# Scattering whole token rows into expert pages, loading expert tiles plainly and weighting them there

## The chip, the cores and the metric

The kernel runs on one core of a Trainium2 chip. The core has five engines, each with an instruction stream of its own that is taken in order: TensorE (PE, matrix products and transposes into PSUM), VectorE (DVE, elementwise work and reductions), ScalarE (ACT, activation functions with a scale and a bias), GpSimd (POOL, here powers and indirect DMAs) and SyncE (SP, here plain DMAs). Engines wait for each other by semaphores. The metric is the device time of one execution in microseconds, the median of several runs.

## The reference, cut to what matters

Two layers, each wrapped in layer norms and a residual. The first is a Mamba-like scan over 4 sequences of 1024 tokens with a width of 256. The second is a mixture of 64 experts (hidden width 176, six choices for each token) with a shared expert. The change touches the second layer alone:

```python
h1 = x + layernorm(scan_layer(layernorm(x)))         # 4096 tokens x 256
xm = layernorm(h1)
probs = softmax(xm @ gate_w.T)                        # 64 experts
topk_w, topk_idx = top_k(probs, 6)
topk_w = topk_w / sum(topk_w)
h = silu(einsum('th,eih->tei', xm, experts_w1))       # needed for the chosen six
y = einsum('tei,ehi->teh', h, experts_w2)
routed = sum over the six choices of topk_w * y
g, u = split(xm @ shared_gate_up.T)
out = h1 + layernorm(routed + (silu(g) * u) @ shared_down.T)
```

## The kernel before, in words

The program runs through six stages, one after the other, with a barrier of all engines between them. All synchronisation is written by hand: every engine's order of work is the order of the code, and a semaphore counts up at each step. Stages with a loop take their semaphores from `loop_semaphores` (L59), which raises each of them by a constant on VectorE at entry (L67) and clears each at the end (L73): 62 names in `scan`, 62 in `route`, 13 in `experts`.

- `prepare` loads weights and first inputs, and works out the decays of the scan. It also writes the table `places` blank in DRAM (16 DMAs).
- `scan` loops over 32 tiles of 128 positions. SyncE loads each tile's input two tiles ahead, into two buffers.
- `route` goes through 8 groups of 4 tiles of 128 tokens: two layer norms, the shared expert, the router's logits, the six best experts, and for each choice its place in the list of its expert. The normed tokens go to DRAM (`xm_rows`). For each group POOL issues 24 indirect DMAs (`scatter_group`, L1264), one for each tile and choice, each of which writes 128 token numbers of 4 bytes into `places`. The two `pow` of the next group's norms (L1100) stand on POOL ahead of the first scatter and behind the twelfth. VectorE waits for them at L960.
- `tables` reads the counts of the experts, and makes from them the list of expert tiles: a tile is 128 places of one expert. POOL gathers the tiles' token numbers, TensorE transposes them, and VectorE writes `rows` (which token a place holds) and `to_rows` (where its result goes).
- `experts` goes through the tiles in rounds of four; here there are 57 rounds, 228 tiles. POOL gathers the 128 token rows of a tile (L1454), TensorE transposes them (L1484), multiplies by the expert's first weights (L1496), transposes the hidden values (L1506) and multiplies by the second (L1514). ACT takes tanh (L1583), moves the turned hidden values out of PSUM (L1588) and scales the result (L1600). VectorE moves the turned tokens (L1552), finishes silu (L1557), and copies the tile's indices (L1542, L1547). POOL scatters the 128 result rows of 1 KB into `y_rows` (L1460), at 8 slots for each token. SyncE loads the expert weights (L1435 to L1440) by a register that it reads from a table. The engines work on different tiles at a time: while TensorE multiplies down tile n, ACT takes tanh of tile n+2 and POOL gathers tile n+7.
- `combine` loads the six result rows of each token, a tile of 128 tokens by one DMA (768 KB), and VectorE adds them up with their weights, starting from the shared expert's result (L1650, six operations of 256 columns for each tile). Then come the layer norm (ACT applies it, L1694) and the residual (L1675).

The order of ACT and of VectorE inside a round of `experts`, which the change rewrites:

```python
# VectorE, tile n                    # ACT, tile n
keep_xT(n + 3)                       tanh(n + 2)
rows(n + 3 + WIDE)                   keep_hT(n + 1)
silu(n + 2)                          wait y(n), y_scattered
targets(n)                           ys = 0.5 * ps_y
```

Of the kernel before, what the change touches and what calls it, by code (L numbers as in the profile page):

```python
# [5 lines left out]
F32 = mybir.dt.float32  # L6
# [69 lines left out]
def prepare(nc, once, c, src, res, kept, x_tiles, places, xm_rows):  # L76
# [12 lines left out]
    names = ("early_loaded late_loaded later_loaded cleared blanked w_dt_scaled a_exp weights_scaled "  # L89
# [3 lines left out]
    with ExitStack() as ctx:  # L93
# [24 lines left out]
        @block.sync  # L118
        def _(sp):
            def load(g):  # L120
                if g >= X:
                    sp.wait_ge(s["normed"], g - X + 1)
                sp.dma_start(xin[:, g % X], group(x_tiles, g)).then_inc(x_loaded[g % X], 16)

            for g in range(X):
                load(g)
            for name in late:
                sp.dma_start(c[name][:], src[name]).then_inc(s["late_loaded"], 16)
            for g in range(X, NG):
# [3 lines left out]
            parts_of_places = places.rearrange("(a p r) o -> a p (r o)", p=128, r=BLANK)  # L133
            sp.wait_ge(s["cleared"], 1)
            sp.wait_ge(s["later_loaded"], 16 * len(later))
            for part in parts_of_places:
                sp.dma_start(part, c["blank"][:]).then_inc(s["blanked"], 16)
            sp.dma_start(xm_rows[B * T:B * T + 128, :], kept["zero"][:]).then_inc(s["blanked"], 16)
            sp.wait_ge(s["late_loaded"], 16 * len(late))
            sp.wait_ge(s["blanked"], 16 * (NE * REGION // (128 * BLANK) + 1))  # L140
# [91 lines left out]
        def _(pool):  # L232
# [9 lines left out]
            nc.gpsimd.memset(kept["zero"][:], 0.0).then_inc(s["cleared"], 1)  # L242
# [132 lines left out]
def scan(nc, c, res, kept, x_tiles):  # L375
# [9 lines left out]
             "y_scaled y_both y_gated y_sq out_done ms_eps rms xl attn x_loaded0 x_loaded1 pool_passed")  # L385
    with loop_semaphores(nc, names) as s, ExitStack() as ctx:
# [50 lines left out]
        def _(sp):  # L437
            with sp.Fori(0, NT // 2) as it:
                for q in range(2):
                    n = 2 * it + q  # L440
                    sp.wait_ge(s["xl"], done(n, 2))
                    sp.dma_start(xin[:, q], x_tiles[:, bass.ds(n, 1), :].rearrange("p a b -> p (a b)")).then_inc(s[f"x_loaded{q}"], 16)

# [427 lines left out]
def route(nc, once, c, tok, x_tiles, xm_rows, places):  # L871

    names = ("x_loaded0 x_loaded1 a_stats a_mean_var a_var a_rstd a_nbias a_norm x2 b_stats b_mean_var b_var b_rstd "
             "b_nbias xm turned xm_turned logits top_max exps inv_sum probs top8 top_idx top_f top_sum top_inv "
             "weights scatters_done sel0 sel1 sel2 sel3 sel4 sel5 pos_done pos_kept slots_f slots xm_stored0 xm_stored1 dve_passed pool_passed "
             "gu0 gu1 gu2 gate_tanh0 gate_tanh1 gate_tanh2 silu0 silu1 silu2 h0 h1 h2 down down_kept before0 run0 run1 run2 run3")
    with loop_semaphores(nc, names) as s, ExitStack() as ctx:
        def sb(name, shape, dt=F32):
            return ctx.enter_context(nc.sbuf_tensor(name, shape, dt))
        xin = sb("p3_x", [128, 2, GT, H])
        an = sb("p3_an", [128, 2, GT, H])  # L890
        xm = sb("p3_xm", [128, 2, GT, H])
        xmT = sb("p3_xmT", [128, 2, KH, GT * TILE])
        st = sb("p3_st", [128, 2, 2, GT, 6])
        mv = sb("p3_mv", [128, 2, 2, GT, 2])
        small = sb("p3_small", [128, 2, 12, GT])
# [3 lines left out]
        idf = sb("p3_idf", [128, 2, GT, 8])  # L899
# [4 lines left out]
        junk = sb("p3_junk", [128, 2, GT * TOPK, NE], mybir.dt.bfloat16)  # L904
        slot_f = sb("p3_slotf", [128, 2, GT, TOPK])
        slot, own, scattered = tok["scatter_to"], tok["own"], tok["scattered"]
# [3 lines left out]
        turn, rt, gbank, ubank, cnt = banks[0:2], banks[2], banks[3:5], banks[5:7], banks[7]  # L910
        blocks = [(b, min(128, SI - 128 * b)) for b in range(SB)]

        cleared = once("route_cleared")
        with nc.Block() as block:
            @block.vector
            def _(dve):
                nc.vector.memset(runs[:], 0.0).then_inc(cleared, 1)
                dve.wait_ge(cleared, 1)

        block = ctx.enter_context(nc.Block())  # L920

        def tile_of(a, n):
            return a[:, bass.ds(n, 1), :].rearrange("p a b -> p (a b)")

        def group_of(a, n):
            return a[:, bass.ds(n * GT, GT), :]

        @block.sync
        def _(sp):
            with sp.Fori(0, NG // 2) as it:  # L930
                for q in range(2):
                    n = 2 * it + q
                    sp.wait_ge(s["x2"], done(n, 2))
                    sp.dma_start(xin[:, q], group_of(x_tiles, n)).then_inc(s[f"x_loaded{q}"], 16)
                for q in range(2):
                    n = 2 * it + q
                    sp.wait_ge(s["xm"], done(n))
                    sp.dma_start(xm_rows[bass.ds(n * GT * TILE, GT * TILE), :].rearrange("(t p) h -> p t h", p=128), xm[:, q])\
                        .then_inc(s[f"xm_stored{q}"], 16)
            for q in range(2):  # L940
                sp.wait_ge(s[f"xm_stored{q}"], 16 * (NG // 2) + LEAD)

        @block.vector
        def _(dve):
            def variance(n, q, w, src, a_stats, a_mean_var, a_var):

                for t in range(GT):
                    last = nc.vector.bn_stats(st[:, q, w, t, :], tile_of(src, n * GT + t))
                last.then_inc(s[a_stats], 1)
                wait_alone(dve, s[a_stats], done(n), s["dve_passed"])  # L950
                for t in range(GT):
                    last = nc.vector.bn_aggr(mv[:, q, w, t, :], st[:, q, w, t, :])
                last.then_inc(s[a_mean_var], 1)
                dve.wait_ge(s[a_mean_var], done(n))
                nc.vector.tensor_scalar(small[:, q, 3 * w], mv[:, q, w, :, 1], EPS, None, ALU.add).then_inc(s[a_var], 1)

            def nbias(n, q, w, a_rstd, a_nbias):

                dve.wait_ge(s[a_rstd], done(n))
                nc.vector.scalar_tensor_tensor(small[:, q, 3 * w + 2], mv[:, q, w, :, 0], -1.0, small[:, q, 3 * w + 1],  # L960
                                               ALU.mult, ALU.mult).then_inc(s[a_nbias], 1)

            def add_attention(n, q, it):

                dve.wait_ge(s["a_norm"], done(n))
                dve.wait_ge(s[f"x_loaded{q}"], 16 * it + 16 + LEAD)
                nc.vector.tensor_tensor(group_of(tok["x2"], n), an[:, q], xin[:, q], ALU.add).then_inc(s["x2"], 1)
                wait_alone(dve, s["x2"], done(n), s["dve_passed"])

            def largest_logit(n, q):  # L970
                dve.wait_ge(s["logits"], done(n))
                nc.vector.tensor_reduce(small[:, q, 6], rt[:, 0:GT * NE].rearrange("p (a b) -> p a b", a=GT),
                                        mybir.AxisListType.X, ALU.max, negate=True).then_inc(s["top_max"], 1)

            def hidden(n, q, b):

                rows, r = blocks[b][1], (q * SB + b) % 2
                dve.wait_ge(s[f"gate_tanh{b}"], done(n))
                nc.vector.scalar_tensor_tensor(gt[0:rows, q, b, :], gt[0:rows, q, b, :], 1.0, gbank[r][0:rows, :],
                                               ALU.add, ALU.mult).then_inc(s[f"silu{b}"], 1)  # L980
                dve.wait_ge(s[f"silu{b}"], done(n))
                nc.vector.tensor_tensor(hT[0:rows, q, b, :], gt[0:rows, q, b, :], ubank[r][0:rows, :], ALU.mult)\
                    .then_inc(s[f"h{b}"], 1)

            def choose(n, q):

                dve.wait_ge(s["exps"], done(n))
                nc.vector.reciprocal(small[:, q, 8], small[:, q, 7]).then_inc(s["inv_sum"], 1)
                dve.wait_ge(s["inv_sum"], done(n))
                nc.vector.tensor_tensor(ex[:, q], ex[:, q], small[:, q, 8][:, :, None].to_broadcast([128, GT, NE]),  # L990
                                        ALU.mult).then_inc(s["probs"], 1)
                wait_alone(dve, s["probs"], done(n), s["dve_passed"])
# [3 lines left out]
                wait_alone(dve, s["top8"], done(n), s["dve_passed"])  # L996
# [4 lines left out]
            def normalise(n, q):  # L1001

                dve.wait_ge(s["top_idx"], done(n))
                nc.vector.tensor_copy(idf[:, q], idx[:, q]).then_inc(s["top_f"], 1)
                nc.vector.tensor_reduce(small[:, q, 9], top[:, q, :, 0:TOPK], mybir.AxisListType.X, ALU.add)\
                    .then_inc(s["top_sum"], 1)
                dve.wait_ge(s["top_sum"], done(n))
                nc.vector.reciprocal(small[:, q, 10], small[:, q, 9]).then_inc(s["top_inv"], 1)
                dve.wait_ge(s["top_inv"], done(n))
                nc.vector.tensor_tensor(group_of(tok["weight"], n), top[:, q, :, 0:TOPK],  # L1010
# [811 lines left out]
```

## Time and profile before

| what | value |
|---|---|
| median of 3 runs (lowest, highest) | 1911.52 us (1911.19, 1915.54) |
| profiled execution, its span | 1910.21 us, 1908.4 us |
| `prepare`, `scan` | 0 to 113.0, to 796.0 us |
| `route`, `tables` | to 1126.5, to 1176.3 us |
| `experts`, `combine` | to 1768.2, to 1908.4 us |
| busy over the span: PE, DVE, ACT, POOL | 73%, 60%, 41%, 47% |
| mean granted TensorE clock | 0.886 of 2.4 GHz |

The bounds of the stages are read from the first and last instructions of each (`experts` from its first transpose to its last scatter). The shares over the whole span mix stages with different limits; what a stage waits for must be read in that stage.

### The profile page before, as it was taken

How to read it: one execution, taken by the hardware profiler on the slowest of the kernel's cores; microseconds unless marked ns; L12 is line 12 of the kernel's file. 1: busy time of each engine (PE TensorE's matmuls, PEld its weight loads, DVE VectorE, ACT ScalarE, POOL GpSimd, SP SyncE). 2: the span in 40 equal slices, each digit the busy share in tenths (PEclk: the TensorE clock that was granted, in tenths of full speed). 3: DMA queues.
4: the chain of work that ended last, by engine and by line, in shares of the span. 5: the costliest groups of instructions: out<-in, count | busy, mean ns of one | idle time of the engine just before them, and what ended most of it. 6: DMA issues, size and time to landing. Idle time of an engine off the chain costs nothing. (4 is left out here: it accounts for less than half of the span.)

```text
span 1908.4 us, 39607 instructions
## 1 busy us (share of the span) xinstructions
PE 1391.6 (73%) x11292; PEld 1056.7 (55%) x11293; DVE 1149.4 (60%) x3627; ACT 774.7 (41%) x2165; POOL 890.1 (47%) x914
## 2 busy tenths in 40 slices
PE   4669999999999999567466623888888888887000
PEld 4547776776777777344344312666666666666000
DVE  3448988998989889356566631333333333333698
ACT  3546656656655655223122201333333333333011
POOL 5112232232223223006776755777777777777000
PEclk9979999999989989768778855999999999999555
DMA  4100000000000000010110002444444444443674
GB/s 137 56 6 7 8 5 5 8 5 5 8 5 5 9 5 7 6 61 12 34 44 11 12 1 85 140 142 146 137 152 139 139 142 140 149 147 103 218 242 165
DMA packets 68168, 136.13 MB, mean 71 GB/s; under 512 B 19617, under 2 KB 39586, under 8 KB 68130
## 3 DMA queue, kind: packets, MB, share of 16 engines
q1 hardware_dynamic: 36912, 69.60, 11.9%
q0 software_dynamic: 28624, 61.48, 9.9%
q10 hardware_dynamic: 2594, 4.60, 0.6%
q8 instruction: 17, 0.28, 0.1%
q14 instruction: 21, 0.17, 0.0%
HBM read 95.51 MB, written 40.11 MB: 71 GB/s over the span
## 5 line engine op out<-in xcount | busy, mean ns | idle before, releaser
L1496 PE MATMUL p_h<-p_w,p_xT 128*128 x920 | 198.5, 339 | 89.0 <-DVE p_xT L1552 40.1
L1454 POOL DMA_INDIRECT p_xe<-xm_rows,p_idx x235 | 226.3, 963 | 75.0 <-issue 69.8
L1460 POOL DMA_INDIRECT y_rows<-p_y,p_to x228 | 224.7, 986 | 69.8 <-issue 32.0
L699 POOL TENSOR_TENSOR small<-small,c_minus_half 128x1 f32<-128x1 f32 x32 | 17.6, 550 | 498.4 <-DVE small L818 498.4
L1514 PE MATMUL p_y<-p_w,p_hT 88*128 x912 | 234.8, 380 | 0.0
L1557 DVE SCALAR_TENSOR_TENSOR p_h<-p_th,p_h 128x176 f32<-128x176 f32 x230 | 77.7, 338 | 253.4 <-ACT p_th L1583 246.3
L1264 POOL DMA_INDIRECT places<-own,scatter_to x192 | 189.7, 988 | 72.9 <-issue 56.7
L1496 PEld LDWEIGHTS p_h<-p_w,p_xT 128*128 128x128 f32 x920 | 138.5, 191 | 138.2 <-issue 136.3
L1583 ACT ACTIVATE p_th<-p_h 128x176 f32<-128x176 f32 x230 | 72.9, 317 | 316.3 <-PE p_h L1496 315.8
L635 ACT ACTIVATE xbd<-xdt 32x128 f32<-32x128 f32 x512 | 157.0, 307 | 68.2 <-DVE xdt L765 62.6
L1552 DVE COPY p_xT<-p_turn 128x256 f32<-128x256 f32 x231 | 98.1, 425 | 136.1 <-PE p_turn L1484 135.2
L1514 PEld LDWEIGHTS p_y<-p_w,p_hT 88*128 88x128 f32 x912 | 155.2, 190 | 12.2
L719 DVE SCALAR_TENSOR_TENSOR acc<-xw,c_conv_w,acc 128x128 f32<-128x128 f32 x480 | 146.8, 356 | 22.4 <-ACT acc L604 17.8
L693 POOL TENSOR_TENSOR v<-r_dAp,c_until 128x512 f32<-128x512 f32 x128 | 149.1, 1194 | 0.0
L1600 ACT ACTIVATE p_y<-p_y 128x256 f32<-128x256 f32 x228 | 87.4, 383 | 111.0 <-PE p_y L1514 108.6
L495 PE MATMUL ring<-v,c_later 128*128 128x512 f32 x256 | 124.8, 612 | 0.4 <-DVE v L780 0.4
L780 DVE TENSOR_TENSOR v<-ring,cbm 128x512 f32<-128x512 f32 x128 | 85.1, 689 | 26.2 <-ACT ring L626 22.9
L1484 PE MATMUL p_turn<-c_ident,p_xe 128*128 128x128 f32 x462 | 90.5, 278 | 13.5 <-DMA p_xe<-xm_rows,p_idx 13.4
L1200 PE MATMUL p_bank<-c_ident,p_xm 128*128 128x128 f32 x64 | 15.0, 412 | 107.4 <-ACT p_xm L1137 107.4
L1506 PE MATMUL p_ht<-c_ident,p_h 128*88 128x128 f32 x458 | 87.8, 274 | 0.0
L1588 ACT ACTIVATE p_hT<-p_ht 88x256 f32<-88x256 f32 x229 | 86.9, 380 | 0.1
L1484 PEld LDWEIGHTS p_turn<-c_ident,p_xe 128*128 128x128 f32 x462 | 63.6, 143 | 41.1 <-DMA p_xe<-xm_rows,p_idx 20.3
(215 smaller groups left out, 2934.3 us busy)
## 6 DMA issues: line engine op xcount, KB each, us to landing
p_y<-y_rows SPq DMA_DIRECT2D x32, 768.0 KB, 4.5
p_w<-in_w SPq DMA_DIRECT2D x128, 176.0 KB
p_x<-in_x SPq DMA_DIRECT2D x16, 512.0 KB, 4.3
xin<-in_x SPq DMA_DIRECT2D x32, 128.0 KB, 2.1
xm_rows<-p_xm SPq DMA_DIRECT2D x8, 512.0 KB, 3.0
out<-p_res ACTq DMA_DIRECT2D x8, 512.0 KB, 4.9
p_xe<-xm_rows,p_idx POOLq DMA_INDIRECT x235
y_rows<-p_y,p_to POOLq DMA_INDIRECT x228
```

What stands on the lines that cost most here:

```text
L495: nc.tensor.matmul(ring[ch % 2][:], c["later"][:], v[:, q, ch].rearrange("p a b -> p (a b)"), start=True, stop=True).then_inc(s[f"d{ch}"], 1)
L635: last = nc.scalar.activation(xbd[CH * h:CH * h + CH, q, ch, :, P * h:P * h + P], src, ACT.Copy)
L693: last = nc.gpsimd.tensor_tensor(v[:, q, ch], dA[:, :, None].to_broadcast([128, HG, CH]), c["until32"][:, None, :].to_broadcast([128, HG, ...
L719: last = nc.vector.scalar_tensor_tensor(acc[:, b], xw[:, q, b, :, k:k + HALF], c["conv_w"][:, b, k:k + 1], acc[:, b], ALU.mult, ALU.add)
L1264: nc.gpsimd.indirect_dma_start(tok["places"], bass.IndirectOffsetOnAxis(ap=tok["scatter_to"][:, q, t, k:k + 1], axis=0), tok["own"][:, q, ...
L1454: pool.indirect_dma_start(xe[:, q], None, xm_rows, bass.IndirectOffsetOnAxis(ap=idx[:, q], axis=0))\
L1460: pool.indirect_dma_start(y_rows, bass.IndirectOffsetOnAxis(ap=to[:, q], axis=0), ys[:, q], None)\
L1484: last = nc.tensor.transpose(ps_x[q % 2][:, k * TILE:(k + 1) * TILE], xe[:, q, k * 128:(k + 1) * 128], c["ident"][:])
L1496: last = nc.tensor.matmul(ps_h[q % 2][:, 0:EI], xT[:, q % 2, k * TILE:(k + 1) * TILE], w1[:, bass.ds(buffer, 1), k * EI:(k + 1) * EI].rear ...
L1506: last = nc.tensor.transpose(ps_t[q % 2][0:EK, k * TILE:(k + 1) * TILE], hh[:, q % 2, k * EK:(k + 1) * EK], c["ident"][:])
L1514: last = nc.tensor.matmul(ps_y[q % 2][:, 0:H], hT[:, q % 2, k * TILE:(k + 1) * TILE], w2[:, bass.ds(buffer, 1), k * H:(k + 1) * H].rearran ...
L1552: nc.vector.tensor_copy(xT[:, q % 2], ps_x[q % 2][:, 0:KH * TILE]).then_inc(s["xT"], 1)
```

## The change

The mathematics stays; the way in which tokens reach the experts is another.

- `scan`: SyncE issues four fills behind each tile's load. 128 DMAs of 491 KB write blank rows over the whole of `x_rows`, a table of 112 pages of 512 rows in DRAM. A row has 274 floats: 256 of the normed token, its six expert numbers, six targets and six halved weights. `prepare` makes the blank rows (three memsets on POOL) and no longer blanks `places`.
- `route` is written out for the 8 groups without a loop, with semaphores that are used once, so nothing is raised or cleared. It looks further ahead (the norms of groups n+2 and n+3), with four buffers. Experts get pages of `x_rows` as they fill (17 more small VectorE operations in each group and a third count on TensorE). POOL scatters whole rows of 1096 bytes, 24 for each group; the second `pow` stands behind 18 of them. The store to `xm_rows` is gone.
- `tables`: the list of tiles now names each tile's page. Gathers, transposes and `rows` are gone; three short tables go out to DRAM and come back.
- `experts`: ACT loads each tile plainly from its page, by a register that it reads from the table of pages. VectorE picks each row's target and weight by the expert number (`pick`), and computes where the result goes (`targets`) from that. POOL only scatters. ACT scales the result by the picked weight.
- `combine`: one reduction over the six rows for each tile, and one addition of the shared result for each group.

The diff, cut to its core:

```diff
 # scan, SyncE, behind the load of tile n
+                    for j in range(4):
+                        sp.dma_start(blank_rows[bass.ds(4 * n + j, 1)].rearrange("a p r -> (a p) r"),
+                                     kept["fill"][0:112].rearrange("p a b -> p (a b)")).then_inc(s["filled"], 16)
...
 # route, POOL
+            for n in range(NG):
+                rstd(n + 3, 0, "a_var", "a_rstd")
+                if n:
+                    pool.wait_ge(s["slots"], n)
+                    scatter_rows(nc, tok, n - 1, range(0, 3))
+                rstd(n + 2, 1, "b_var", "b_rstd")
+                if n:
+                    scatter_rows(nc, tok, n - 1, range(3, GT))
...
+def scatter_rows(nc, tok, n, tiles):
+    r = n % 4
     for t in tiles:
         for k in range(TOPK):
-            nc.gpsimd.indirect_dma_start(tok["places"], bass.IndirectOffsetOnAxis(ap=tok["scatter_to"][:, q, t, k:k + 1], axis=0),
-                                         tok["own"][:, q, t, k:k + 1], None).then_inc(tok["scattered"][q], 16)
+            nc.gpsimd.indirect_dma_start(tok["x_rows"], bass.IndirectOffsetOnAxis(ap=tok["scatter_to"][:, r, t, k:k + 1], axis=0),
+                                         tok["row"][:, r, t, :], None).then_inc(tok["scattered"][n], 16)
...
 # route, VectorE, order of a group
+            for n in range(NG):
+                nbias_b(n + 1)
+                nbias_a(n + 2)
+                variance_a(n + 3)
+                largest_logit(n)
+                hidden(n, 0)
+                choose(n)
+                second_input(n + 2)
+                normalise(n)
+                hidden(n, 1)
+                mark(n)
+                hidden(n, 2)
+                find_places(n)
...
 # experts, POOL
-                    gather(WIDE * it + q + WIDE + 3, (q + 3) % WIDE)
                     scatter(WIDE * it + q, q)
...
 # experts, VectorE
+            def pick(n, q):
+                expert = tok["expert"][:, bass.ds(n, 1)]
+                dve.wait_ge(s["y_kept"], done(n, WIDE))
+                nc.vector.scalar_tensor_tensor(picked[:, q, 0], xe[:, q, H:H + TOPK], expert, xe[:, q, H + TOPK:H + 2 * TOPK],
+                                               ALU.is_equal, ALU.mult, accum_out=target_f[:, q]).then_inc(s["target"], 1)
+                nc.vector.scalar_tensor_tensor(picked[:, q, 1], xe[:, q, H:H + TOPK], expert, xe[:, q, H + 2 * TOPK:ROW],
+                                               ALU.is_equal, ALU.mult, accum_out=weight[:, q]).then_inc(s["weight"], 1)
+            def targets(n, q, round_of_q):
+                dve.wait_ge(s["target"], done(n))
+                nc.vector.scalar_tensor_tensor(blank[:, q], target_f[:, q], 0.0, c["blank"][:, q:q + 1], ALU.is_equal, ALU.mult)\
+                    .then_inc(s["target_kept"], 1)
+                dve.wait_ge(s["target_kept"], done(n))
+                dve.wait_ge(y_scattered[q], 16 * round_of_q + 16)
+                nc.vector.scalar_tensor_tensor(to[:, q], blank[:, q], -1.0, target_f[:, q], ALU.add, ALU.add)\
+                    .then_inc(s["targets"], 1)
...
                     keep_xT(n + 3, (q + 3) % WIDE)
-                    rows(n + 3 + WIDE, (q + 3) % WIDE)
                     silu(n + 2, (q + 2) % WIDE)
                     targets(n, q, it)
+                    pick(n + 3, (q + 3) % WIDE)
...
 # experts, ACT
+            def load_x(n, q):
+                page = act.value_load(tok["page"][0:1, bass.ds(n, 1)], min_val=0, max_val=PAGES * PAGE // 128 - 1)
+                act.dma_start(xe[:, q], pages[bass.ds(page, 1)].rearrange("a p r -> (a p) r")).then_inc(s[f"x_loaded{q}"], 16)
...
                     tanh(n + 2, (q + 2) % WIDE)
                     keep_hT(n + 1, (q + 1) % WIDE)
+                    act.wait_ge(s["weight"], done(n + 3))
+                    act.wait_ge(s["turned"], done(n + 3))
+                    load_x(n + 3 + WIDE, (q + 3) % WIDE)
                     act.wait_ge(s["y"], done(n))
                     act.wait_ge(y_scattered[q], 16 * it + 16)
-                    nc.scalar.activation(ys[:, q], ps_y[q % 2][:, 0:H], ACT.Copy, scale=0.5).then_inc(s["y_kept"], 1)
+                    nc.scalar.activation(ys[:, q], ps_y[q % 2][:, 0:H], ACT.Identity, scale=weight[:, q]).then_inc(s["y_kept"], 1)
...
 # combine, VectorE
-                for k in range(TOPK):
-                    if k:
-                        dve.wait_ge(s["summed"], TOPK * n + k)
-                    before = acc[:, g % 2, t] if k else tok["shared"][:, n, :]
-                    nc.vector.scalar_tensor_tensor(acc[:, g % 2, t], yg[:, n % WIDE, k, :], tok["weight"][:, n, k:k + 1],
-                                                   before, ALU.mult, ALU.add).then_inc(s["summed"], 1)
+                nc.vector.tensor_reduce(acc[:, n // GT % 2, n % GT], yg[:, n % WIDE].rearrange("p k h -> p h k"),
+                                        mybir.AxisListType.X, ALU.add).then_inc(s["summed"], 1)
...
+                nc.vector.tensor_tensor(acc[:, g % 2], acc[:, g % 2], tok["shared"][:, GT * g:GT * g + GT, :], ALU.add)\
+                    .then_inc(s["with_shared"], 1)
```

## Rows read from the trace of the kernel before

**Rows 1.** Stages; columns: us, busy time by engine, PEclk, DMA share, GB/s.
```profile
113.00:796.00 683.00, 639.04 (x7584) 480.52 (x7584) 587.40 (x1216) 411.48 (x1152) 183.53 (x192) 0.96 0.02 6
796.00:1126.50 330.50, 190.81 (x608) 125.88 (x608) 193.56 (x1009) 73.89 (x200) 183.21 (x184) 0.74 0.09 26
...
1176.30:1768.20 591.90, 496.19 (x2752) 400.86 (x2752) 204.20 (x920) 224.79 (x687) 448.13 (x460) 0.99 0.44 140
1768.20:1908.40 140.20, 0.00 (x0) 0.00 (x0) 115.76 (x280) 16.59 (x32) 9.26 (x9) 0.50 0.62 210
```

**Rows 2.** Groups in `experts` (1200 to 1700 us): busy us, mean ns, idle before.
```profile
L1514 PE MATMUL p_y<-p_w,p_hT 88*128 x784 | 201.8, 380 | 0.0
L1460 POOL DMA_INDIRECT y_rows<-p_y,p_to x196 | 193.2, 986 | 59.8 <-issue 27.8 <-ACT p_y L1600 18.3 <-DVE p_to L1547 13.7
L1454 POOL DMA_INDIRECT p_xe<-xm_rows,p_idx x196 | 188.8, 963 | 59.7 <-issue 59.7
...
L1600 ACT ACTIVATE p_y<-p_y 128x256 f32<-128x256 f32 x195 | 74.7, 383 | 95.0 <-PE p_y L1514 92.5 <-issue 2.4
```

**Rows 3.** Timeline of TensorE, two expert tiles: start us, duration us.
```profile
1187.87 1.03 PE L1514 MATMUL p_y<-p_w,p_hT 88*128 x4
...
1189.78 1.03 PE L1514 MATMUL p_y<-p_w,p_hT 88*128 x4
```

**Rows 4.** Timeline of all engines, one expert tile.
```profile
1402.92 0.32 ACT L1583 ACTIVATE p_th<-p_h 128x176 f32<-128x176 f32 x1 [1.41 <-PE p_h L1496]
...
1403.27 0.34 DVE L1557 SCALAR_TENSOR_TENSOR p_h<-p_th,p_h 128x176 f32<-128x176 f32 x1 [1.42 <-ACT p_th L1583]
1403.53 0.15 DVE L1547 COPY p_to<-to_rows 128x1 uint32 x1
```

**Rows 5.** Timeline of VectorE in `tables`: dependent small operations.
```profile
1131.32 0.15 DVE L1344 TENSOR_SCALAR p_cell<-p_cell 128x1 f32<-128x1 f32 x1
1131.50 0.15 DVE L1345 TENSOR_SCALAR p_cell<-p_cell 128x1 f32<-128x1 f32 x1
...
1132.13 0.33 DVE L1350 SCALAR_TENSOR_TENSOR p_hit<-p_begin,p_cell,p_one 128x64 f32<-128x64 f32 x1
...
1132.51 0.15 DVE L1352 TENSOR_SCALAR p_cell<-p_cell 128x1 f32<-128x1 f32 x1
```

**Rows 6.** Sequencer steps by source line: ns min/median/max, first and last start.
```profile
L1435 SPq TENSOR_LOAD <-freed x64: 427/450/807, 1167.1 to 1707.2; - x64
...
L1438 SPq DMA_DIRECT2D p_w<-in_w x64: 358/360/373, 1168.3 to 1713.9; - x64
...
L1430 ACTq TENSOR_LOAD <-rounds x1: 482/482/482, 1182.5 to 1182.5; - x1
```

**Rows 7.** One group of `route`, stage window.
```profile
970.40:1007.80 37.40, 23.55 (x78) 15.61 (x77) 24.30 (x129) 9.34 (x26) 25.93 (x26) 0.77 0.15 42
```

**Rows 8.** VectorE groups in three rounds of `route` (970.4 to 1082.5 us).
```profile
L960 DVE SCALAR_TENSOR_TENSOR p_small<-p_mv,p_small 128x4 f32<-128x4 f32 x6 | 1.0, 159 | 23.3 <-POOL p_small L1100 23.3
...
L972 DVE TENSOR_REDUCE p_small<-p_bank 128x4 f32<-128x256 f32 x3 | 1.3, 420 | 0.0
```

**Rows 9.** The scatters of `route` and `tables`, by source line.
```profile
L1264 POOL DMA_INDIRECT places<-own,scatter_to x192: 954/958/1977, 862.0 to 1156.2; - x192
```

**Rows 10.** Timeline of VectorE at both ends of `route`, idle time in brackets.
```profile
807.91 0.11 DVE L917 MEMSET run<- 128x64 f32 x1 [12.30 <-PEq L63]
...
1126.58 0.11 DVE L1317 MEMSET p_one<- 128x64 f32 x1 [19.11 <-PEq L69]
```

**Rows 11.** Timeline of VectorE in `combine`, two tiles' first operations.
```profile
1779.67 0.48 DVE L1650 SCALAR_TENSOR_TENSOR p_acc<-p_y,weight,shared 128x256 f32<-128x256 f32 x1 [18.36 <-DMA p_y<-y_rows]
...
1782.67 0.48 DVE L1650 SCALAR_TENSOR_TENSOR p_acc<-p_y,weight,shared 128x256 f32<-128x256 f32 x1
```

**Rows 12.** Groups of instructions in `combine`.
```profile
L1675 DVE TENSOR_TENSOR p_res<-p_acc,x 128x1024 f32<-128x1024 f32 x8 | 9.8, 1219 | 2.1 <-ACT p_acc L1694 2.1
...
L1694 ACT ACTIVATE p_acc<-p_acc,p_small 128x256 f32<-128x256 f32 x32 | 16.6, 588 | 125.4 <-DVE p_small L1668 125.4
```

More of the change, by code:

```diff
@@ L1310, in _, with then, both @@
             steps = [0]
-            def then(ins):
+            def then(*made):
                 steps[0] += 1
-                ins.then_inc(step, 1)
-                dve.wait_ge(step, steps[0])
+                made[-1].then_inc(s["step"], 1)
+                dve.wait_ge(s["step"], steps[0])
+            def both(make):
+                then(*[make(j, c["tile"][:, j:j + 1], cell[:, j]) for j in range(J)])
+            nc.vector.memset(tok["tile"][:, MAXT:], 0)
+            nc.vector.memset(tok["page"][:, MAXT:], 0)
+            nc.vector.memset(tok["expert"][:, MAXT:], 0.0)
             nc.vector.memset(one[:], 1.0)
-            dve.wait_ge(counted, 1)
+            dve.wait_ge(s["counted"], 1)
             then(nc.vector.tensor_scalar(cnt[:], ps[:], 127.0, None, ALU.add))
@@ new lines, in _ @@
+            for j in range(J):
+                nc.vector.tensor_copy(ints[:, 0, j:j + 1], cell[:, j, 6:7])
+                last = nc.vector.tensor_copy(ints[:, 1, j:j + 1], cell[:, j, 8:9])
+            last.then_inc(s["ints_ready"], 1)
+            both(lambda j, t, x: nc.vector.tensor_scalar(x[:, 7:8], t, end[:, NE - 1:NE], float(NE), ALU.is_ge, ALU.mult))
+            for j in range(J):
+                last = nc.vector.tensor_tensor(floats[:, j:j + 1], cell[:, j, 0:1], cell[:, j, 7:8], ALU.add)
@@ L1403, in experts @@
     blank_targets = once("expert_blank_targets")
-    names = ("w_loaded rows turned xT h tanh silu h_turned hT y y_kept targets pool_passed")
+    names = ("w_loaded x_loaded0 x_loaded1 x_loaded2 x_loaded3 turned xT h tanh silu h_turned hT y y_kept "
+             "target weight target_kept targets pool_passed act_passed")
     with loop_semaphores(nc, names) as s, ExitStack() as ctx:
@@ L1588, in keep_hT @@
                 nc.scalar.activation(hT[:, q % 2], ps_t[q % 2][0:EK, 0:2 * TILE], ACT.Copy).then_inc(s["hT"], 1)
+            for n in range(WIDE):
+                load_x(n, n)
             tanh(0, 0)
-            tanh(1, 1)
+            for n in range(WIDE - 1):
+                if n == 1:
+                    tanh(1, 1)
+                act.wait_ge(s["weight"], done(n))
+                act.wait_ge(s["turned"], done(n))
+                load_x(n + WIDE, n)
             keep_hT(0, 0)
@@ L1679, in _ @@
                 for t in range(GT):
+                    if g >= 2 and t == 0:
+                        dve.wait_ge(s["result"], g - 1)
                     sums(GT * g + t)
```

742 lines of the change are left out of this document (380 added, 362 removed).

## The prediction, made before the result was known

> **What bounds the kernel now.** I read the stage windows first. The profiled execution took 1910.21 us for a span of 1908.4 us, 1.3 us under the median of the three runs (1911.52 us); I sum against 1910.2 us and take the difference as nothing, since about 0.3% (6 us) is what a measurement of this kernel can tell from no change. The windows [rows 1] show different limits: `scan` (683.00 us) has TensorE busy for 639.04 us; `route` (330.50 us) has no engine busy for more than 193.56 us; `experts` (591.90 us from its first transpose to its last scatter) has POOL busy for 448.13 us; `combine` has VectorE busy for 115.76 us of 140.20 us. Between `route` and `experts` lie 49.80 us of `tables` (1126.50 to 1176.30).
>
> The groups of `experts` come next [rows 2]. Per tile POOL issues a gather (963 ns) and a scatter (986 ns), each behind an idle 59.7 / 196 = 0.30 us that is nearly all "issue" for the gather. That is 2.56 us for a tile, and 228 tiles (57 rounds of four) make 584 us: POOL is the bound. The reader should then see what TensorE alone would need: where it isn't held up, the same matmuls of two tiles start 1.91 us apart [rows 3]. So the gather is worth at most 0.65 us a tile, 148 us in all, if nothing else takes its place.
>
> **Experts: a cycle through ACT.** POOL keeps one scatter per tile (1.29 us with its gap) and stops being the bound. What matters is the order written for ACT: tanh(n+2), keep_hT(n+1), then the waits for `weight` and `turned` of tile n+3, a register load and a DMA issue (load_x), then the wait for y(n), ys(n), and only then tanh(n+3). On VectorE, silu(n+2), which waits for tanh(n+2), stands ahead of targets(n) and pick(n+3), and pick(n+3) is what sets `weight` of n+3. So each tile walks a closed chain, tanh, silu, targets, pick, load_x, ys, next tanh, whose length is the tile's period p. No deeper buffer shortens it: behind the waiting ACT queue stand ys(n), which POOL's scatter waits for, and tanh(n+3), which silu and then TensorE wait for. Its pieces:
>
> - tanh to silu: 1403.27 − 1402.92 = 0.35 us; silu to the operation behind it on VectorE: 0.26 us [rows 4].
> - targets(n) is two operations that depend on each other, where one copy stood. Dependent 128x1 operations of `tables` start 0.18 us apart; with a register step for the tile's index, whose price I put at 0.1 us, 0.3 us. pick is two accumulating operations on 6 columns. An accumulating one on 64 columns frees its successor after 1132.51 − 1132.13 = 0.38 us [rows 5]; on 6 columns some 0.3, and the second one's issue 0.2: 0.5 us. Together 1.45 us from tanh to `weight`.
> - load_x: SyncE does the same kind of step for the expert weights. Its register load starts at 1167.1 and the DMA issue that uses it at 1168.3, so 1.2 us, and the issue takes 0.36 us; ACT's own register load took 482 ns against SyncE's 450 ns [rows 6]. I take 1.55 us. Below: 0.45 + 0.36 = 0.8 us if the arithmetic between them were free; above: 1.9 us, with SyncE's longest load of 0.81 us.
> - the two waits before ys, 0.2 us, an estimate from the spacing of dependent operations. ys itself changes from a Copy (383 ns [rows 2]) to a scaling with a pointer operand; the nearest row is combine's Identity with two, 588 ns. TensorE's result y(n) is due before that point, since the down-projection of tile n needs nothing of this chain. The next tanh can start some 0.1 us before ys ends (keep_hT does so behind tanh); I take 0.4 us, between 0.28 and 0.49.
>
> Sum: 1.45 + 1.55 + 0.2 + 0.4 = 3.6 us, against 2.56 before and 1.91 of TensorE. Bounds: 1.1 + 0.8 + 0.1 + 0.28 ≈ 2.25, and 1.6 + 1.9 + 0.3 + 0.5 = 4.3. I take 3.6 because SyncE's issue shows the register arithmetic in full, not only its load. The stage is then 12 us to fill the pipeline (some three periods and the first ys), 227 periods, and 1.5 us for the last scatter: 830.7 us for p = 3.6, against 591.9, **+239 us**. The page's load itself lands long before its use (four buffers, over 10 us ahead); a page tile of 1096 B rows is 7% more bytes than the gather moved, in a longer stage than one that filled 0.44 of the DMA engines.
>
> **Route and tables.** A group of `route` takes 37.40 us with POOL busy for 25.93 us and VectorE for 24.30 us [rows 7]. VectorE loses 23.3 / 3 = 7.8 us of it to POOL's pow (L1100), which stands behind twelve scatters [rows 8]; the deeper look-ahead removes most of that. What is left is POOL's own 24 scatters. These now carry whole rows: 986 ns (the y rows) instead of 958 ns [rows 9], so 25.93 + 24 × 0.03 + 24 × 0.30 ≈ 33.9 us a group. VectorE's 17 more operations on 64 to 256 columns, about 4.4 us by the reductions and small operations of [rows 5, 8], go into the time that it waited; it comes to some 32 us. Seven periods × 3.4 us = −24 us. Below, with deeper overlap, VectorE's 32 us (−38 us); above, if the pow still stalls half the time, −8 us.
>
> At entry VectorE sat idle for 12.30 us and at the end of `route` for 19.11 us [rows 10]. The entry holds the clearing of scan's 62 loop semaphores and the raising of route's 62, so about 0.09 us each (12.30 / 124 = 0.10 with the barrier): writing the route out saves 5.7 us there and 5.2 us at the end. `tables` loses two gathers and two transposes and gains a page lookup, seven more names (0.65 us twice) and a first load that waits for a table: I put these at +1 us. Together **−34 us**, bounds −50 to −12.
>
> **Combine.** Two tiles' sums start 1782.67 − 1779.67 = 3.00 us apart [rows 11]. One reduction of 1536 elements replaces them: 256 elements took 0.42 us [rows 8] and a 128x1 operation 0.15 us [rows 5], so 1.06 ns an element and 0.15 + 1.63 = 1.78 us. 32 × 1.22 = −39 us; eight adds of shared, 1219 ns each like the residual add [rows 12], give back 10 us: **−29 us**. The loads have to keep up: 29.4 MB in the remaining 104 us or so is 283 GB/s, where the stage moved 210 GB/s at a share of 0.62, so 339 GB/s full: tight but possible. If they can't, 10 us less is gained.
>
> **Scan's fills, prepare.** The 128 fills move 62.9 MB, 92 GB/s over `scan`, which uses 0.02 of the DMA engines; `experts` moves 140 GB/s at 0.44, so they take about 0.3 of the engines [rows 1]. The queued-behind work is SyncE's x load of the next tiles, due 21 us (683 / 32) later; four fills take about 6 us at full rate. I cost them at nothing; without that cover it is up to 6 us × 32. The 16 blanking DMAs in `prepare` hide behind TensorE's work in the same way as their three memsets: nothing.
>
> **Sum.** 1910.2 − 34 − 29 + (13.5 + 227 p − 591.9) = 1268.8 + 227 p. For p = 3.6: **2086 us**. Equal to before at p = 2.82.
>
> **Rivals.**
> - *The chain is only the data path's (faster).* If ACT's register steps run ahead of its waits, p falls to 2.25 us and the time to 1780 us; it decides from p = 2.82 down, that is with 0.8 us of my 3.6 gone. For it: TensorE does such register loads per tile now and still reaches 1.91 us. Against: TensorE's load is not behind a wait that closes a loop; ACT's is. Chance 0.08.
> - *The strided reduction runs at half rate (slower still).* combine's reduction reads with a stride of 1 KB; no row here shows such a read. At two cycles an element it adds 1.63 × 32 = 52 us: 2138 us. Chance 0.10. The Trainium skill ("Advanced Engine Details and Errata", section "SBUF Cachelines") says that SBUF lines are 16 bytes and that reads which change line each time pay a penalty; no run here shows it, and by it this rival would hold.
> - *TensorE falls to its 1.2 GHz level in `experts`.* The granted clock is 0.99 there and 0.74 in `route`, where TensorE is busy for 0.58 of the stage [rows 1]. With p = 3.6 it would be busy for about half. A tile at half clock is 2 × 1.91 = 3.82 us: 2136 us. Chance 0.08.
> - My forecast, as above: 0.74; its own range, from p = 3.1 (1972 us) to p = 4.0 (2177 us).
>
> **How the numbers follow.** The likeliest case gives 2086 us. Range: 1960 to 2190 us, which holds the forecast's own range, both slower rivals and p from 3.05 to 4.05; it leaves out the faster rival (0.08) and a tenth for steps that I mis-sized. Faster by over 0.3%: 0.08, the first rival. Within 0.3% needs p within 0.03 of 2.82: 0.01. Slower: 0.91.
>
> **What would show it.** In the changed `experts`: a tile period well above 2.56 us, POOL and TensorE both idle in every tile, ACT's idle before ys put down to VectorE's pick or to nothing but issue, and ACT's register load starting after pick ends. In `route`: no pow wait on VectorE and a group near 34 us. In `combine`: a reduction of about 1.8 us. In `scan`: the same 683 us with the DMA share near 0.3. I am wrong if pick finishes before ACT asks for it, so that the period is POOL's 1.29 us or TensorE's 1.91 us, or if the fills hold up the x loads.

## The result, and the profile after

The changed kernel takes 1964.03 us (median of 4 runs, 1959.24 to 1969.47) against 1913.52 us before (4 runs): a ratio of 1.0265, 95% interval 1.0227 to 1.0304. It is slower, as forecast, and the time lies just inside the stated range, at its lower edge. But the forecast rise was 175 us and the measured one is 50 us, so the prediction's sum was wrong. The profiled execution took 1969.47 us, 5.4 us over its median.

The stages of the changed kernel, `scan` to `combine` with `tables` in the middle (columns as in [rows 1]):

```profile
113.40:799.80 686.40, 643.60 (x7584) 483.91 (x7584) 588.01 (x1216) 411.82 (x1152) 183.53 (x192) 0.96 0.29 98
799.80:1092.80 293.00, 187.06 (x624) 118.92 (x624) 214.21 (x1136) 73.01 (x200) 180.91 (x184) 0.77 0.28 95
1092.80:1133.70 40.90, 0.66 (x2) 0.50 (x2) 10.69 (x78) 0.00 (x0) 25.33 (x26) 0.50 0.32 97
1133.70:1830.50 696.80, 561.53 (x2752) 397.06 (x2752) 297.64 (x1841) 222.50 (x687) 220.51 (x230) 0.99 0.41 123
1830.50:1967.60 137.10, 0.00 (x0) 0.00 (x0) 120.22 (x128) 16.61 (x32) 8.08 (x8) 0.50 0.62 215
```

Set against [rows 1], the 59.2 us by which the span grew (1967.6 against 1908.4) split up as follows:

| stage | before | after | change | forecast |
|---|---|---|---|---|
| `prepare` and `scan` | 796.0 | 799.8 | +3.8 | 0 |
| `route` and `tables` | 380.3 | 333.9 | −46.4 | −34 |
| `experts` | 591.9 | 696.8 | +104.9 | +239 |
| `combine` | 140.2 | 137.1 | −3.1 | −29 |

So the loss sits in `experts` alone, where POOL's busy time fell by half (448 to 220 us) and the stage still grew. The timeline of one stretch of it, all engines, with the rows that follow each other picked out (start, duration, engine; in brackets the idle time before and what the profile puts it down to):

```profile
1399.41 0.47 ACT L1667 ACTIVATE p_y<-p_y,p_weight 128x256 f32<-128x256 f32 x1 [2.34 <-PE p_turn L1528]
...
1400.77 1.12 PE L1558 MATMUL p_y<-p_w,p_hT 88*128 x4
...
1401.83 0.34 ACTq L1635 DMA_DIRECT2D p_xe<-x_rows  x1
...
1402.28 0.47 ACT L1667 ACTIVATE p_y<-p_y,p_weight 128x256 f32<-128x256 f32 x1 [1.92 <-PE p_y L1558]
1402.65 0.31 ACT L1640 ACTIVATE p_th<-p_h 128x176 f32<-128x176 f32 x1
...
1402.99 0.34 DVE L1611 SCALAR_TENSOR_TENSOR p_h<-p_th,p_h 128x176 f32<-128x176 f32 x1 [1.59 <-ACT p_th L1640]
1403.24 0.15 DVE L1601 SCALAR_TENSOR_TENSOR p_blank<-p_targetf,c_blank 128x1 f32<-128x1 f32 x1
...
1403.43 0.16 DVE L1605 SCALAR_TENSOR_TENSOR p_to<-p_blank,p_targetf 128x1 uint32<-128x1 f32 x1
...
1403.55 0.23 DVE L1593 SCALAR_TENSOR_TENSOR p_picked<-p_xe,expert 128x6 f32<-128x6 f32 x1
...
1403.85 0.08 DVE L1595 DVE_READ_ACCUMULATOR p_picked<-p_xe,expert 128x1 f32 x1
...
1404.69 0.34 ACTq L1635 DMA_DIRECT2D p_xe<-x_rows  x1
...
1405.14 0.47 ACT L1667 ACTIVATE p_y<-p_y,p_weight 128x256 f32<-128x256 f32 x1 [1.92 <-PE p_y L1558]
...
1407.54 0.38 PE L1528 MATMUL p_turn<-c_ident,p_xe 128*128 128x128 f32 x2
...
1408.00 0.47 ACT L1667 ACTIVATE p_y<-p_y,p_weight 128x256 f32<-128x256 f32 x1 [1.92 <-PE p_y L1558]
...
1411.40 0.47 ACT L1667 ACTIVATE p_y<-p_y,p_weight 128x256 f32<-128x256 f32 x1 [2.33 <-PE p_turn L1528]
```

The rows are the chain that the prediction walked: tanh 1402.65, silu 1402.99, the two operations of targets 1403.24 and 1403.43, pick from 1403.55 to 1403.93, the issue of the page load at 1404.69 (until 1405.03), ys at 1405.14. From ys to ys it is 2.86 us (1402.28, 1405.14, 1408.00), and 3.40 us where the loop turns (1408.00 to 1411.40); over the 228 tiles 3.00 us in the mean, from the first and last ys (1147.1 and 1828.3). Between pick's end and the DMA issue ACT has nothing but register steps for 0.76 us, and its register load of this tile starts at 1404.0, behind the end of pick:

```profile
L1634 ACTq TENSOR_LOAD <-page x1: 276/276/276, 1404.0 to 1404.0; - x1
```

The bracket at ys says that it waited 1.92 us for TensorE's result. That can't be the cause: TensorE's last multiplication ended at 1400.77 + 1.12 = 1401.89, 0.39 us before ys, and belonged to the tile after (it stands behind the transposes that waited for the next tile's silu). The releaser shown is only the last one that the wait could have been for.

The page load is not what the chain waits for. The page asked for at 1401.83 is the one that TensorE transposes at 1407.54, so it has 5.7 us to land, and in experiments 3 and 8 such a load landed 2.2 us after its issue (median).

Sequencer steps of ACT by line, over the whole stage: the register load of the page, then the DMA issue that uses it (ns min/median/max).

```profile
L1634 ACTq TENSOR_LOAD <-page x235: 273/278/475, 1130.3 to 1827.2; - x118
```

```profile
L1635 ACTq DMA_DIRECT2D p_xe<-x_rows x235: 344/344/401, 1131.2 to 1827.8; - x118
```

`combine`: the reduction and the addition of the shared result (busy us, mean ns).

```profile
L1715 DVE TENSOR_REDUCE p_acc<-p_y 128x256 f32<-128x1536 f32 x32 | 86.6, 2736 | 12.9 <-DMA p_y<-y_rows 12.9
...
L1720 DVE TENSOR_TENSOR p_acc<-p_acc,shared 128x1024 f32<-128x1024 f32 x8 | 9.8, 1225 | 0.3
```

One reduction takes 2736 ns where 1.78 us was reckoned, and six weighted additions took 3.00 us [rows 11].

`route`: the third group, as [rows 7]; then VectorE's line that waited for POOL's pow, as in [rows 8], over six groups (862 to 1065 us); then the scatters of whole rows, as [rows 9].

```profile
927.50:960.50 33.00, 23.34 (x78) 14.73 (x77) 27.20 (x142) 9.43 (x26) 25.84 (x26) 0.82 0.35 119
```

```profile
L948 DVE SCALAR_TENSOR_TENSOR p_small<-p_mv,p_small 128x4 f32<-128x4 f32 x9 | 1.1, 158 | 6.7 <-POOL p_small L1143 6.7
```

```profile
L1303 POOL DMA_INDIRECT x_rows<-row,scatter_to x192: 956/960/1560, 861.6 to 1122.9; - x192
```

A group takes 33.0 us in place of 37.4 us, VectorE's wait for the pow fell from 7.8 us a group to 6.7 us over six groups, and a scatter of 1096-byte rows costs POOL 960 ns where one of 4 bytes cost 958 ns.

### The profile page after: what moved, and what is told of

Same layout as the page of the kernel before. It is cut to its first block and busy times, and to the rows that moved or that the text cites. A ratio compares the mean times of both kernels' runs of the same rounds, so it can differ in the third digit from the quotient of the medians.

```text
span 1967.6 us, 41755 instructions
## 1 busy us (share of the span) xinstructions
PE 1457.1 (74%) x11306; PEld 1048.4 (53%) x11307; DVE 1269.6 (65%) x4533; ACT 771.9 (39%) x2166; POOL 653.6 (33%) x680
## 5 line engine op out<-in xcount | busy, mean ns | idle before, releaser
L1508 POOL DMA_INDIRECT y_rows<-p_y,p_to x228 | 218.6, 959 | 475.9 <-ACT p_y L1667 475.3
L1667 ACT ACTIVATE p_y<-p_y,p_weight 128x256 f32<-128x256 f32 x228 | 107.9, 473 | 462.5 <-PE p_y L1558 326.6
L1558 PE MATMUL p_y<-p_w,p_hT 88*128 x912 | 254.5, 401 | 0.3 <-ACT p_hT L1645 0.3
L1303 POOL DMA_INDIRECT x_rows<-row,scatter_to x192 | 187.9, 979 | 66.1 <-issue 57.2
L1550 PE MATMUL p_ht<-c_ident,p_h 128*88 128x128 f32 x458 | 96.4, 292 | 93.5 <-DVE p_h L1611 93.5
L1550 PEld LDWEIGHTS p_ht<-c_ident,p_h 128*88 128x88 f32 x458 | 38.2, 123 | 149.4 <-DVE p_h L1611 149.1
L1715 DVE TENSOR_REDUCE p_acc<-p_y 128x256 f32<-128x1536 f32 x32 | 86.6, 2736 | 12.9 <-DMA p_y<-y_rows 12.9
## 6 DMA issues: line engine op xcount, KB each, us to landing
x_rows<-fill SPq DMA_DIRECT2D x128, 479.5 KB, 5.2
```

The costliest lines, as they stand in the source:

```text
L1303: nc.gpsimd.indirect_dma_start(tok["x_rows"], bass.IndirectOffsetOnAxis(ap=tok["scatter_to"][:, r, t, k:k + 1], axis=0), tok["row"][:, r, ...
L1508: pool.indirect_dma_start(y_rows, bass.IndirectOffsetOnAxis(ap=to[:, q], axis=0), ys[:, q], None)\
L1550: last = nc.tensor.transpose(ps_t[q % 2][0:EK, k * TILE:(k + 1) * TILE], hh[:, q % 2, k * EK:(k + 1) * EK], c["ident"][:])
L1558: last = nc.tensor.matmul(ps_y[q % 2][:, 0:H], hT[:, q % 2, k * TILE:(k + 1) * TILE], w2[:, bass.ds(buffer, 1), k * H:(k + 1) * H].rearran ...
L1667: nc.scalar.activation(ys[:, q], ps_y[q % 2][:, 0:H], ACT.Identity, scale=weight[:, q]).then_inc(s["y_kept"], 1)
L1715: nc.vector.tensor_reduce(acc[:, n // GT % 2, n % GT], yg[:, n % WIDE].rearrange("p k h -> p h k"), mybir.AxisListType.X, ALU.add).then_in ...
```

## The experiments

The times are medians. The kernel before took 1906.5 to 1911.2 us beside them, and each ratio is to the runs of before on the same chip.

**1. ys ahead of the page load.** Theory: the closed chain sets the tile period. Rival: VectorE's added operations, or the landing of the page loads, set it.

```diff
 # experts, ACT, behind keep_hT(n + 1)
+                    act.wait_ge(s["y"], done(n))
+                    act.wait_ge(y_scattered[q], 16 * it + 16)
+                    nc.scalar.activation(ys[:, q], ...)
                     act.wait_ge(s["weight"], done(n + 3))
                     act.wait_ge(s["turned"], done(n + 3))
                     load_x(n + 3 + WIDE, (q + 3) % WIDE)
-                    act.wait_ge(s["y"], done(n))
-                    act.wait_ge(y_scattered[q], 16 * it + 16)
-                    nc.scalar.activation(ys[:, q], ...)
```

> Theory (closed chain): with ys ahead of the page load on ACT, ys leaves the chain, tanh to weight 1.31 us and load 1.1 us stay: 2.5 us, 2.65 with the loop branch; 1964 - 227 x 0.35 = about 1885 us. Rival (VectorE's operations or the landing of loads): 1964 us within 10, or slower since each load starts later.

Measured: 1895.59 us, ratio 0.9936 (0.9915 to 0.9958), 68 us under the changed kernel. tanh now follows tanh after 2.50 us (2.90 where the loop turns), mean 2.70 us: the chain without ys. In its table of waits tanh has taken ys's place, and waits for nothing that the profile shows, which is ACT's own register steps (in total, times, longest; from 1200 to 1700 us):

```profile
ACT p_th L1640 <- issue: 325.9, 185, 2.0
```

**2. pick ahead of silu.** A wait of pick for the targets of the tile before is added, so that the buffers stay safe.

```diff
 # experts, VectorE
                     keep_xT(n + 3, (q + 3) % WIDE)
+                    pick(n + 3, (q + 3) % WIDE)
                     silu(n + 2, (q + 2) % WIDE)
                     targets(n, q, it)
-                    pick(n + 3, (q + 3) % WIDE)
```

> Theory (a closed chain through ACT sets the tile period of the experts stage): with pick ahead of silu on VectorE, but ys still behind the page load on ACT, pick waits for ys of the tile before, and a shorter chain is left: ys 0.47 us, pick and its semaphores 0.6, load steps 1.1, about 2.2 us, 2.35 with the loop branch: 1964 - 227 x 0.65 = about 1816 us. Rival (either order alone opens the chain, and the two gains do not need each other): as with both orders changed, about 1748 us.

This was put down when experiment 3 had been measured, hence its 1748 us.

Measured: 1790.15 us, ratio 0.9359 (0.9333 to 0.9385). ys follows ys after 2.20 us (2.34 at the loop's turn), mean 2.25. It is 26 us faster than expected: the chain of 2.2 us was right, but the turn adds 0.14 us only once in four tiles, where 0.15 us had been put on every tile. The chain that is left shows in the waits (1200 to 1550 us): pick waits for ys, and ys for ACT's own steps. So one order alone doesn't bring the time of both.

```profile
ACT p_y L1668 <- issue: 198.1, 156, 1.5
...
DVE p_picked L1594 <- ACT p_y L1668: 122.0, 156, 1.1
```

**3. Both orders.** The edits of 1 and 2 together, with the added wait:

```diff
                 dve.wait_ge(s["y_kept"], done(n, WIDE))
+                dve.wait_ge(s["targets"], done(n, WIDE))
```

> Theory (closed chain): with pick ahead of silu and ys ahead of the load nothing of the chain is left; ACT's own stream (1.16 us of operations beside 1.1 us of load steps) and TensorE's 1.91 us come next: a period of about 2.0 us, 1964 - 227 x 1.0 = about 1737 us. Rival (VectorE's operations or the landing of loads): 1964 us within 10.

Measured: 1748.13 us, ratio 0.9164 (0.9143 to 0.9184). The period is 2.07 us in the mean: 1.87 to 2.04 us, and 2.38 us where the loop turns (means over the run). The window of the stage shows TensorE busy for 469.20 of 483.20 us, and by the table of waits what ACT still waits for is the pick of its own round:

```profile
1120.80:1604.00 483.20, 469.20 (x2752) 400.34 (x2752) 294.88 (x1841) 239.00 (x687) 220.42 (x230) 0.99 0.58 178
```

```profile
ACT p_th L1641 <- DVE p_picked L1596: 159.5, 162, 1.3
```

Moving two blocks of code, with no operation removed, takes 216 us off the changed kernel (1964.03 − 1748.13) and turns its loss into a gain. That excludes the rival as what sets the changed kernel's period, and also any cause in the amount of work. What keeps the period above TensorE's 1.91 us is not settled; experiment 8 tried the pick.

**4. The register load twice.** The suspected cost doubled, on the changed kernel. A version without the lookup was not run.

```diff
                 page = act.value_load(tok["page"][0:1, bass.ds(n, 1)], min_val=0, max_val=PAGES * PAGE // 128 - 1)
+                page = act.value_load(tok["page"][0:1, bass.ds(n, 1)], min_val=0, max_val=PAGES * PAGE // 128 - 1)
```

> The changed kernel with the register load of the page done twice, the second value used. Theory (closed chain with the load's register steps in it): a load and the check of its value take about 0.5 us more per tile, 227 x 0.5 = +115 us: about 2079 us. Rival (register steps run ahead of the waits, the chain is held by something else, such as the landing of the page): no change, 1964 us within 10.

Measured: 2087.91 us, ratio 1.0933 (1.0904 to 1.0961), +124 us. The second load by source line, with its arithmetic and the check of its value, and ys on the timeline (3.40 us apart, 4.0 at the loop's turn, against 2.86 and 3.41):

```profile
L1635 ACTq TENSOR_LOAD <-page x235: 273/284/695, 1122.2 to 1945.4; - x118
L1635 ACTq FUSED_REGOPS  x235: 147/152/162, 1122.5 to 1945.7; - x118
L1635 ACTq SEQ_ASSERT  x235: 18/18/18, 1122.7 to 1945.8; - x118
```

```profile
1399.31 0.47 ACT L1668 ACTIVATE p_y<-p_y,p_weight 128x256 f32<-128x256 f32 x1 [2.47 <-PE p_y L1558]
...
1402.73 0.47 ACT L1668 ACTIVATE p_y<-p_y,p_weight 128x256 f32<-128x256 f32 x1 [2.48 <-PE p_y L1558]
...
1406.13 0.47 ACT L1668 ACTIVATE p_y<-p_y,p_weight 128x256 f32<-128x256 f32 x1 [2.46 <-PE p_y L1558]
...
1410.13 0.47 ACT L1668 ACTIVATE p_y<-p_y,p_weight 128x256 f32<-128x256 f32 x1 [3.01 <-issue]
```

The added steps take 284 + 152 + 18 = 454 ns by their medians, and with the gaps between them every tile is 0.54 us longer (3.40 against 2.86): they are in the chain in full. The profile again calls most of the longer wait one for TensorE (2.47 us), though nothing was done to TensorE.

**5. The reduction over neighbours.** combine's reduction reads six neighbouring floats in place of six rows; this changes what is summed.

```diff
-  yg[:, n % WIDE].rearrange("p k h -> p h k")
+  yg[:, n % WIDE].rearrange("p k h -> p (k h)").rearrange("p (h k) -> p h k", k=TOPK)
```

> The changed kernel with combine's reduction over six neighbouring floats in place of six rows 1 KB apart; so the sums are those of other numbers. Theory A (the 1 KB stride makes the reduction slow): 1.78 us as the rate of the 128x256 reduction gives, 32 x 0.96 = -31 us: about 1933 us. Theory B (a reduction with six elements for each result is slow however they lie): 2.74 us as now, 1964 us within 10.

Measured: 1936.28 us, ratio 1.0135 (1.0108 to 1.0162), 28 us under the changed kernel. The same reduction takes

```profile
L1715 DVE TENSOR_REDUCE p_acc<-p_y 128x256 f32<-128x1536 f32 x32 | 55.2, 1748 | 14.0 <-DMA p_y<-y_rows 13.9
```

1748 ns: the forecast's 1.78 us was right for a read of neighbours. The stride of 1 KB alone costs 0.99 us a tile.

**6. Three additions in place of the reduction.**

```diff
-  nc.vector.tensor_reduce(a, yg[:, n % WIDE].rearrange("p k h -> p h k"), mybir.AxisListType.X, ALU.add)
+  nc.vector.tensor_tensor(yg[:, n % WIDE, 0:3], yg[:, n % WIDE, 0:3], yg[:, n % WIDE, 3:6], ALU.add)
+  nc.vector.tensor_tensor(a, yg[:, n % WIDE, 0], yg[:, n % WIDE, 1], ALU.add)
+  nc.vector.tensor_tensor(a, a, yg[:, n % WIDE, 2], ALU.add)
```

> The changed kernel with combine's reduction done by three additions (768, 256 and 256 columns). By the rate of the additions of 1024 columns (1219 ns) 0.95 + 0.42 + 0.42 us, with the waits between them 1.9 us for a tile in place of 2.74: 32 x 0.84 = -27 us, about 1937 us, whichever of the two theories of the reduction holds. Rival (combine is by now held by the loads of 768 KB a tile): less than 10 us gained.

Measured: 1938.03 us, ratio 1.0135 (1.0108 to 1.0162), 26 us less. The three take 0.953 + 0.425 + 0.425 us:

```profile
L1716 DVE TENSOR_TENSOR p_y<-p_y 128x768 f32<-128x768 f32 x32 | 30.5, 953 | 13.7 <-DMA p_y<-y_rows 13.7
L1721 DVE TENSOR_TENSOR p_acc<-p_acc,p_y 128x256 f32<-128x256 f32 x32 | 13.6, 425 | 1.1
L1719 DVE TENSOR_TENSOR p_acc<-p_y 128x256 f32<-128x256 f32 x32 | 13.6, 425 | 1.1
```

The waits for loads come to 13.7 us in all, as before the 12.9 us at the reduction; the loads aren't the limit here.

**7. The fills added to the kernel before.** The table that they fill is not used there.

```diff
                     sp.dma_start(xin[:, q], ...)
+                    for j in range(4):
+                        sp.dma_start(blank_rows[bass.ds(4 * n + j, 1)].rearrange("a p r -> (a p) r"),
+                                     kept["fill"][0:112].rearrange("p a b -> p (a b)")).then_inc(s["filled"], 16)
+            sp.wait_ge(s["filled"], 16 * 4 * NT + LEAD)
```

> The kernel before with the 128 fills (62.9 MB) added to its scan and nothing else; the table that they fill is not used. Theory (hidden behind TensorE's and VectorE's work in scan): 1912 us within 5. Rival (the fills delay the x loads of the next tiles, or scan's end): up to 6 us for each of 32 tiles; in the trace scan would be longer by that, +20 us or more.

Measured: 1907.62 us (12 runs) against 1906.54 us, ratio 1.0008 (0.9992 to 1.0024). Its `scan`, and the transfers in it (KB each, median us to landing):

```profile
112.50:791.40 678.90, 634.47 (x7584) 476.74 (x7584) 588.29 (x1216) 411.24 (x1152) 183.66 (x192) 0.97 0.30 99
```

```profile
x_rows<-fill SPq DMA_DIRECT2D x128, 479.5 KB, 5.2
xin<-in_x SPq DMA_DIRECT2D x32, 128.0 KB, 2.1
```

`scan` took 678.90 us with the DMA share at 0.30, and the x loads still landed in 2.1 us: hidden, as costed. (The profile's 479.5 KB are units of 1024 bytes, the 491 KB of the text.)

**8. The page asked for one tile later,** on top of both orders.

```diff
-                    act.wait_ge(s["weight"], done(n + 3))
-                    act.wait_ge(s["turned"], done(n + 3))
-                    load_x(n + 3 + WIDE, (q + 3) % WIDE)
+                    act.wait_ge(s["weight"], done(n + 2))
+                    act.wait_ge(s["turned"], done(n + 2))
+                    load_x(n + 2 + WIDE, (q + 2) % WIDE)
```

> Both orders changed, and ACT loads page n+6 in place of n+7, behind the pick of tile n+2, which is done a tile earlier. Theory (what is left at 2.11 us a tile is ACT's wait for the pick of the same round): the wait goes, TensorE's 1.91 us is next: 2.0 us, 1748 - 227 x 0.1 = about 1725 us. Rival (a page that is asked for one tile later lands too late, or ACT's stream itself sets 2.1 us): 1748 us or more.

Measured: 1810.12 us, ratio 0.9485 (0.9464 to 0.9507): 62 us slower than experiment 3. The expectation fell. TensorE's transposes now wait for the page's DMA, a wait that the table of experiment 3 doesn't have (here from 1200 to 1650 us):

```profile
PEld p_turn L1528 <- DMA p_xe<-x_rows: 26.6, 45, 1.3
...
PE p_turn L1528 <- DMA p_xe<-x_rows: 9.1, 23, 0.9
```

The two lines overlap (weight load and multiplication of the same transposes), so TensorE waited for pages for some 27 us. One such page, by the timeline: asked for at 1403.82, it is the second tile that TensorE turns after that, at 1407.03, after a wait of 0.45 us.

```profile
1403.82 0.34 ACTq L1636 DMA_DIRECT2D p_xe<-x_rows  x1
...
1407.03 0.20 PEld L1528 LDWEIGHTS p_turn<-c_ident,p_xe 128*128 128x128 f32 x2 [0.45 <-DMA p_xe<-x_rows]
```

That is 3.2 us from asking to use, where the changed kernel had 5.7 us: the rival that the page lands too late has its part. The mean period is 2.37 us against 2.07, so the window of 450 us is some 57 us longer, and the 27 us are about half of that. How the rest passes through ACT's stream was not taken apart, and whether deeper buffers would win anything stays open.

**9. The same with the three additions.** The edits of 8 and 6.

> The same with the three additions in combine: 27 us less than without them, about 1700 us. Rival (with a faster combine its loads of 768 KB become the limit): at most 10 us less.

Measured: 1785.60 us (5 runs), ratio 0.9363 (0.9342 to 0.9384): 25 us off experiment 8, the price of the additions again, but not the 1700 us, since experiment 8 had already missed.

**10. Both orders and the three additions.** The edits of 3 and 6.

> Both orders changed (page n+7 asked for as in the changed kernel) and the three additions in combine. The two act in different stages, so their gains add: 1748 - 27 = about 1721 us. Rival (combine's loads become the limit, or the experts stage leaves more for combine): 1740 us or more.

Measured: 1728.57 us (5 runs), ratio 0.9037 (0.9017 to 0.9056). The additions took off 20 us here, 25 and 26 us in 9 and 6, of 27 expected. In the profiled executions `combine` itself fell from 137.3 us (experiment 3) to 113.4 us, 23.9 us; the rest of the difference lies in stages that the edit doesn't touch. This version beats both kernels: 182 us under the kernel before.

## Why the prediction was wrong, point by point

- **The closed chain through ACT: right.** It is there link by link, and each experiment that opens or lengthens it moves the mean period to within 0.1 us of what its links gave beforehand: from 3.00 us to 2.70 without ys, 2.25 without tanh, silu and targets, 2.07 with both orders changed, and to 3.55 with the register load doubled.
- **The size of its links: the step that failed.** The sum was 3.6 us, the chain is 2.86 us. tanh to the end of pick: 1.28 us, 1.45 reckoned (its pieces as listed make 1.41). load_x: 1405.03 − 1403.93 = 1.10 us with the wake-up in it, 1.55 reckoned, the largest error. The waits before ys: 0.1 us, 0.2 reckoned. ys to tanh: 0.37 us, 0.4 reckoned. load_x was priced by SyncE's rows [rows 6] (450 ns for the load, 1.2 us until the issue), and ACT's single row there (482 ns) seemed to bear that out. But that was the first register load of a stage, and those that follow take 278 ns; and SyncE's 1.2 us hold two waits between the load and its use, which ACT doesn't have there; from pick's end to its DMA issue ACT needs 0.76 us, waking included.
- **A term left out:** the turn of the loop lies in the chain too, +0.54 us once in four tiles, 0.14 us a tile. Together 3.00 us: 227 × (3.00 − 3.6) = −136 us, which is what `experts` fell short of its forecast (104.9 − 239 = −134 us).
- **The page load put at nothing: right here, with less room than was said.** It was to be asked for over 10 us ahead of its use; it is 5.7 us. Experiment 8, with a shorter period and the page asked for a tile later, runs into it.
- **combine: the rival with chance 0.10 was the case in kind, at some 60% of its price.** The step that failed is the price of 1.06 ns an element for a read that strides by 1 KB: 2736 ns against 1748 ns contiguous, so −3.1 us in place of −29, and 0.99 × 32 = 32 us where the rival had 52. It is not two cycles an element as the rival had it, but 1.57 times the contiguous time. The Trainium skill ("Advanced Engine Details and Errata", section "SBUF Cachelines") states the penalty for a read that changes line each time without a figure; experiment 5 agrees with it (2736 against 1748 ns).
- **route and tables: right in kind, 12 us too small.** Most of the pow's wait went, and POOL's scatters set the group (25.84 us busy and 24 gaps of 0.30 us make 33.0). `route` alone gained 37.5 us of 35 forecast; scatters of whole rows cost no more than those of 4 bytes (960 against 958 ns), where I had added 28 ns each. `tables` gained 8.9 us where I had put +1 us: behind the last scatter came two gathers and transposes, and that is 19.2 us before (1157.1 to 1176.3) and 9.8 us after (1123.9 to 1133.7).
- **The fills: right**, by experiment 7. The 3.8 us by which `scan` ended later is within its variation: the same code took 686.4 us here and 678.9 and 675.2 us in experiments 1 and 3.
- **The two other rivals fell.** Register steps are not taken ahead of the waits (the load at 1404.0, and experiment 4), and TensorE's granted clock stayed at 0.99 in `experts`.

The two errors had opposite signs, −134 us in `experts` and +26 in `combine`, with −9 us in the stages before; together they explain the forecast's 117 us above the profiled execution. That the time fell inside the range at all was luck: by the prediction's own sum p = 3.00 gives 1268.8 + 227 × 3.00 = 1950 us, below the range's 1960 us and outside the forecast's own p of 3.1 to 4.0, and only the opposite error in `combine` lifted it.

## What to carry to other kernels

When work moves to an engine that takes its stream in order, walk the whole round: if what it waits for hangs on its own earlier result, the round's length is the period, whatever the busy shares say, and the remedy is the order of the code. Register loads and branches of a loop belong to that round, and their price is to be taken from rows of the same engine in the steady state, not from the first of a stage (here 278 against 475 ns). A release named by the profile is a candidate only; look when the named work ended.

## What the runs showed of the hardware that was not expected

- In the changed kernel a register load on ACT takes 278 ns in the median (273 at the least), and 475 ns the first time in the stage. With the arithmetic and the check on its value each costs the tile 0.54 us where it lies in the chain (experiment 4).
- A reduction of 1536 floats into 256 takes 1748 ns on neighbours and 2736 ns on rows 1 KB apart.
- An indirect DMA from POOL costs POOL the same for rows of 4 bytes and of 1096 bytes (958 and 960 ns in the median).
- 62.9 MB of fills beside 679 us of `scan` cost nothing that 12 runs can tell (1.0008, interval 0.9992 to 1.0024).
